# Decays and dt in attention's PSUM bank behind turned hn, turned x in a score bank, VectorE's normalising between the layer norm's halves: two attention layers around a Mamba-2 block on eight cores

## The chip, the cores and the metric

The kernel runs on the 8 cores of one Trainium2 chip, each with its own share of the work and no traffic between cores. The metric is device time of the slowest core, in microseconds (us). The profiled execution shows one core, the slowest (core 4). The engines of a core are TensorE (PE; PEld is its weight load), VectorE (DVE), ScalarE (ACT), GpSimd (POOL) and SyncE (SP), each with an instruction queue that runs in order and waits on semaphores.

## The reference

Input x is (4, 1024, 256), the context (4, 77, 256), everything float32. Three parts follow one another:

```python
# 1: cross attention, 16 heads of 64, and a layer norm
probs = softmax(where(mask, -inf, (x@Wq+bq) @ (ctx@Wk+bk).T / 8))
x = layer_norm(x + (probs @ (ctx@Wv+bv)) @ Wo + bo) * gamma + beta            # h
# 2: Mamba-2 block with residual
z, xBC, dt = split(rms(x) @ in_proj); dt = softplus(dt + dt_bias)
xh, Bm, Cm = split(silu(conv_b + causal_conv4(xBC)))
state = state * exp(dt * A) + dt * xh (outer) Bm;  y = state . Cm + D_skip * xh
x = x + rms(y * silu(z)) @ out_proj
# 3: cross attention, 8 heads of 32, with residual, on layer_norm(x)
out = x + softmax(q @ k.T / sqrt(32)) @ v @ Wo
```

## The kernel before

Each core takes one batch element's half of 512 tokens as 4 full tiles of 128 (tiles 4 to 7), and ahead of them the 4 tiles of the sequence's first half (0 to 3), for which only the state has to be carried; cores that own the first half run them with the state cleared at tile 4. Carried tiles need attention, the layer norm, hn, B and x of the conv, and the state; full tiles also z, C, the mix inside the tile, the output projection and the second attention.

After a prologue that folds the weights, all engines run the same software pipeline, written out by hand. `run_steps(iterations, steps)` goes through rounds i; in round i it runs each step of the engine's list for tile t = i - lag, in the order of the list. Rounds 0, 1 (within the prologue), 2 to 8 (REST) use `steps`, rounds 9 to 12 (LAST) `last_steps`. Each engine has its own lists, and their order is its queue's order. A step waits for the semaphores of what it reads, and also for the readers of the PSUM bank it writes.

What goes round, for tile t:

- Round t: TensorE scores0 (L1113) writes three groups of heads into PSUM banks 0, 1 and 2; VectorE takes maxima and subtracts (s0_shift, L841), ScalarE takes exps, VectorE sums (s0_sums, L862) and multiplies all 1232 columns by the reciprocals (s0_norm, L871, the instruction of L874).
- Round t+1: TensorE turn_probs0 (L1150), which waits for s0_norm; ScalarE p0_move; attend0 (L1194) accumulates in bank 5. VectorE y0_add (L784) and y0_scale (L794, the first half of the layer norm); ScalarE y0_square (L598) makes the variance; GpSimd y0_scale (L439) two one-column instructions (L435, and the pow of L437); VectorE y0_norm (L799, the second half) waits for the pow.
- Round t+2: ScalarE h_square, GpSimd h_scale, VectorE hn_norm (L835), TensorE turn_hn (L1143, bank 5), ScalarE hn_move (L655), then the projections: project_bc (L1164), project_dt (L1184), project_in (L1172: x channels, and z for full tiles), ScalarE conv_in_bc, dt_exps, conv_in_x (L675: one copy and four bias moves), gate_tanh; VectorE dt_in, dt_first, the convolutions of x (L926: 12 small instructions with the rest of softplus between them), gate_in; GpSimd conv_bc (L505).
- Round t+3: TensorE turn_x (L1222), decays (L1232), turn_b, decays_between (L1290), inherit; ScalarE decay (L628), x_move for full or x_weigh (L608, eight instructions) for carried tiles, seg_exps; GpSimd x_weight, x_dt, x_tail; VectorE causal (L823), mix.
- Round t+4: TensorE mix, add_state, turn_u (L1281), project_out; ScalarE u_move (L690), u_square; VectorE next_state, gate, x2_add, xn_norm. Round t+5: the second attention.

Banks: 0, 1, 2 scores; 3 and 4 turned probabilities; 5 attention's accumulator, turned hn and turned u; 6 x projection, turned x and the state's addend; 7 B, C, z. Bank 2 also holds y, dt, the decays and C.B (`dt_ps`, `cs_ps`, `g_ps`), so project_dt and decays wait for the scores' readers.

TensorE's main list, which sets the order around the change (the other engines' stand in the diff below):

```python
steps = [(turn_xn, 5), (mix, 4), (scores0, 0), (turn_probs0, 1), (turn_hn, 2), (add_state, 4),
         (project_bc, 2), (project_dt, 2), (turn_u, 4), (project_in, 2), (attend0, 1), (turn_x, 3), (decays, 3), (turn_b, 3),
         (project_out, 4), (decays_between, 3), (inherit, 3)]
```

## Time and profile before

| | |
|---|---|
| median of 3 runs | 279.76 us (279.2 to 281.88) |
| the profiled execution | 280.51 us; span of its slowest core 278.7 us |
| spans of the eight cores | 269.8 to 278.7 us |
| busy in the span | TensorE 238.0 us (85%), VectorE 200.4 (72%), ScalarE 118.9 (43%), GpSimd 106.3 (38%) |
| mean granted TensorE clock, by core | 0.907 to 0.955 |

The span is cut by TensorE's turn_hn, which runs once a round: it starts at 72.21, 88.76, 108.87, 126.40, 144.03, 163.82, 188.60 and 213.94 us in rounds 2 to 9 of core 4. What comes before is loading and prologue; the last output row is added at 276.14. Rows of the timeline give start, duration, engine, line, instruction and tile, and in brackets the idle time of the engine just before it with what ended it. Bank tiles are all named `ps`; `sc` are the scores, `st` the one-column statistics, `hg` and `h` the layer norm's two halves, `wk` and `wv` hold the gate and y in the main part.

### The profile page before, as it was taken

What the parts mean: (1) busy time and instruction counts of PE and PEld (TensorE: products, weight loads), DVE (VectorE), ACT (ScalarE), POOL (GpSimd) and SP (SyncE); (2) the same over time, 40 slices, a digit from 0 to 9 for tenths busy, and PEclk for the clock granted to TensorE, in tenths of its full rate; (3) what the DMA queues carried; (4) which work ended last, traced back from release to release, by engine and by line L of the source; (5) the groups of instructions that cost most, each with busy time, mean ns of one, the idle gap of its engine ahead of it and who ended that gap; (6) DMA issues with size and microseconds to landing.
All of it is one profiled execution on the core that took longest, in us unless ns stands there. A gap on an engine that the chain in (4) does not pass through costs nothing. (4 is left out here: it accounts for less than half of the span.)

```text
span 278.7 us, 3789 instructions; the slowest of 8 cores (269.8 to 278.7 us)
## 1 busy us (share of the span) xinstructions
PE 238.0 (85%) x1153; PEld 183.2 (66%) x1153; DVE 200.4 (72%) x501; ACT 118.9 (43%) x332; POOL 106.3 (38%) x172
## 2 busy tenths in 40 slices
PE   5499959989895997998979969679958989599895
PEld 3498758667773875857757657368826767377683
DVE  5046891257897867989989899884985699865651
ACT  1006310142635545657558456417533644252521
POOL 9100400011343304534455367195668446533200
PEclk9658986999999599999999999968995999979999
DMA  5999500010101001000010000000000000000000
GB/s 100 286 276 300 174 1 0 2 39 1 39 2 39 1 0 40 2 14 25 4 39 1 18 3 0 19 0 4 0 0 0 4 1 0 19 0 22 0 21 19
DMA packets 10660, 10.56 MB, mean 38 GB/s; under 512 B 1808, under 2 KB 10000, under 8 KB 10640
## 3 DMA queue, kind: packets, MB, share of 16 engines
q1 hardware_dynamic: 10208, 9.87, 12.2%
...
q8 instruction: 10, 0.16, 0.2%
q14 instruction: 10, 0.08, 0.1%
HBM read 9.79 MB, written 0.52 MB: 37 GB/s over the span
## 5 line engine op out<-in xcount | busy, mean ns | idle before, releaser
L1139 PE MATMUL ps<-vo,pT 128*128 128x256 f32 (+1 forms) x200 | 47.9, 388 | 1.0 <-ACT pT L563 1.0
L1139 PEld LDWEIGHTS ps<-vo,pT 128*128 128x128 f32 (+1 forms) x200 | 37.6, 195 | 8.5 <-issue 4.0
L934 DVE SCALAR_TENSOR_TENSOR xbc<-raw,cols,xbc 128x128 f32<-128x128 f32 x96 | 37.9, 410 | 1.1 <-ACT xbc L667 1.1
L1122 PE MATMUL ps<-qk,xT 128*128 128x462 f32 (+1 forms) x96 | 37.1, 509 | 0.6 <-DVE qk L983 0.6
L1160 PEld LDWEIGHTS ps<-hnT,w_in 128*128 128x128 f32 x180 | 23.7, 208 | 6.5 <-ACT hnT L658 5.3
L1160 PE MATMUL ps<-hnT,w_in 128*128 128x128 f32 x180 | 25.6, 296 | 1.7 <-ACT hnT L658 1.4
L557 ACT ACTIVATE sc<-sc 128x462 f32<-128x462 f32 (+1 forms) x32 | 16.4, 527 | 24.8 <-DVE sc L759 24.3
L1122 PEld LDWEIGHTS ps<-qk,xT 128*128 128x128 f32 x96 | 18.0, 191 | 13.3 <-issue 11.0
L435 POOL TENSOR_SCALAR st<-st 128x1 f32<-128x1 f32 x24 | 5.8, 243 | 53.9 <-ACT junk L600 31.3
L513 POOL TENSOR_TENSOR bc_part<-raw,cols 128x128 f32<-128x128 f32 (+1 forms) x24 | 13.4, 557 | 20.3 <-ACT xbc L667 19.1
L759 DVE TENSOR_TENSOR sc<-ps,mx 128x462 f32<-128x462 f32 (+1 forms) x32 | 17.9, 559 | 2.3
L516 POOL TENSOR_TENSOR xbc<-xbc,bc_part 128x128 f32<-128x128 f32 (+1 forms) x24 | 18.6, 777 | 1.9
L753 DVE TENSOR_REDUCE mx<-ps 128x6 f32<-128x462 f32 (+1 forms) x32 | 17.6, 550 | 1.8 <-PE ps L1126 1.0
L667 ACT ACTIVATE xbc<-raw,cols 128x128 f32<-128x128 f32 x44 | 18.7, 484 | 0.5
L520 POOL TENSOR_TENSOR xb<-xb,rv 128x256 f32<-128x256 f32 x8 | 5.9, 734 | 32.9 <-DMA xb<-in_x 32.9
L563 ACT COPY pT<-ps 128x512 f32<-128x512 f32 (+1 forms) x28 | 12.8, 489 | 8.2 <-PE ps L1132 8.1
L1132 PE MATMUL ps<-ident,sc 128*128 128x128 f32 (+1 forms) x100 | 15.3, 286 | 0.8 <-DVE vo L983 0.5
L1132 PEld LDWEIGHTS ps<-ident,sc 128*128 128x128 f32 (+1 forms) x100 | 12.3, 146 | 5.3 <-issue 2.7
L437 POOL TENSOR_TENSOR st<-st,mhalf 128x1 f32<-128x1 f32 x24 | 13.2, 549 | 2.0
L874 DVE TENSOR_TENSOR sc<-sc,sm 128x1232 f32<-128x1232 f32 x8 | 13.4, 1670 | 0.1
L1109 PE MATMUL ps<-wo,vz 128*128 128x256 f32 (+1 forms) x34 | 10.6, 487 | 2.9 <-DVE vz L1043 2.9
L1266 PE MATMUL ps<-wqT,seg 128*128 128x64 f32 x64 | 11.0, 345 | 2.1 <-DVE seg L832 2.1
...
## 6 DMA issues: line engine op xcount, KB each, us to landing
...
```

The costliest lines, as they stand in the source:

```text
L513: pool.tensor_tensor(bc_part[:, 0:c - JB, :], raw[:, JB:c, k - 1:k - 1 + P], cw[:, JB:c, k - 1:k].to_broadcast([P, c - JB, P]), ALU.mult). ...
L516: pool.tensor_tensor(x, x, bc_part[:, 0:c - JB, :], ALU.add).then_inc(bc_tap[k], 1)
L557: return act.activation(sc[:, h0 * SK:h1 * SK], sc[:, h0 * SK:h1 * SK], ACT.Exp)
L667: e = act.activation(xbc[:, t % 3, j, :], raw[:, j, HALO:], ACT.Identity, bias=cb[:, j:j + 1], scale=cw[:, j, HALO:TAPS])
L753: dve.tensor_reduce(mx[:, h0:h1], ps[g][:, 0:(h1 - h0) * SK].rearrange("p (h k) -> p h k", k=SK), axis=AX_X, op=ALU.max).then_inc(mxs[g], 1)
L759: dve.tensor_tensor(sc[:, h0 * SK:h1 * SK].rearrange("p (h k) -> p h k", k=SK), ps[g][:, 0:(h1 - h0) * SK].rearrange("p (h k) -> p h k", k ...
L874: dve.tensor_tensor(s, s, sm0[:, :].unsqueeze(2).to_broadcast([P, H0, SK]), ALU.mult).then_inc(s0_prob, 1)
L934: i = dve.scalar_tensor_tensor(x, raw[:, j, k - 1:k - 1 + P], cw[:, j, k - 1:k], x, ALU.mult, ALU.add)
L1122: pe.matmul(ps[g][:, 0:w], xT[:, k, :], qk0[:, k, h0 * SK:h0 * SK + w], start=(k == 0), stop=False)
L1132: m = pe.transpose(dst[0:rows, i * P:(i + 1) * P], sc[:, k * P:k * P + rows], ident[:, :])
L1139: m = pe.matmul(acc, pT[0:rows, k, :], vo[0:rows, k * D:(k + 1) * D], start=(k == 0), stop=(k == len(kts) - 1))
L1160: m = pe.matmul(ps[6 + g][:, c:c + P], w_in[:, k, DI + j * P:DI + (j + 1) * P], hnT[:, k, :], start=(k == 0), stop=(k == KD - 1))
```

## The change

It moves steps in the lists and tiles in PSUM; no arithmetic is added or taken.

- The decays and dt (`cs_ps`, `dt_ps`) go from bank 2 to the free columns of bank 5, attention's. decays comes behind turn_hn and add_state, ahead of the projections, and takes new waits for bank 5's other users; ScalarE's decay comes behind hn_move. turn_hn, attend0, turn_u and attend1 wait for the readers of dt and decays.
- C.B leaves decays for a step of its own, cross, behind project_in; causal waits for it, not for decay's exp.
- Turned x of tiles 0 to 5 goes to bank 1, a score bank. turn_x comes ahead of project_in; on ScalarE x_move and x_weigh come ahead of u_move and conv_in_x; scores0 waits for them before group 1.
- In TensorE's main list turn_u comes behind project_in and cross.
- VectorE's s0_norm comes between y0_scale (and causal, x2_add) and y0_norm.
- GpSimd's x_weight comes ahead of conv_bc.

```diff
-        x_ps, z_ps, inter_ps = ps[6], ps[7], ps[7]
+        x_ps = [ps[1] if t < TILES - 2 else ps[6] for t in range(TILES)]
+        z_ps, inter_ps = ps[7], ps[7]
-        dt_ps = ps[2][:, 256:256 + HM]
-        cs_ps = ps[2][:, 0:2 * HM]
+        dt_ps = ps[5][:, D:D + HM]
+        cs_ps = ps[5][:, D + HM:D + 3 * HM]
@@ gpsimd
-                     (u_scale, 4), (conv_bc, 2), (x_weight, 3), (y0_scale, 1), (x_dt, 3), (x_tail, 3), (x2_scale, 4), (x_skip, 3)]
+                     (u_scale, 4), (x_weight, 3), (conv_bc, 2), (y0_scale, 1), (x_dt, 3), (x_tail, 3), (x2_scale, 4), (x_skip, 3)]
@@ scalar
-            steps = [(conv_silu, 3), (h_square, 2), (s0_exps_first, 0), (hn_move, 2), (s0_exps_rest, 0),
-                     (p0_move, 1), (conv_in_bc, 2), (dt_exps, 2), (u_move, 4), (conv_in_x, 2), (u_square, 4), (gate_tanh, 2),
-                     (p0_move_last, 1), (mask, -1), (x_move, 3), (decay, 3), (b_move, 3), (x_weigh, 3), (y0_square, 1), (x2_square, 4),
+            steps = [(conv_silu, 3), (h_square, 2), (s0_exps_first, 0), (hn_move, 2), (decay, 3), (s0_exps_rest, 0),
+                     (p0_move, 1), (conv_in_bc, 2), (dt_exps, 2), (x_move, 3), (x_weigh, 3), (u_move, 4), (conv_in_x, 2), (u_square, 4), (gate_tanh, 2),
+                     (p0_move_last, 1), (mask, -1), (b_move, 3), (y0_square, 1), (x2_square, 4),
                      (seg_exps, 3)]
...
+            last_steps = [(h_square, 2), (xn_move, 5), (conv_silu, 3), (hn_move, 2), (decay, 3), (u_square, 4), (conv_in_bc, 2), (dt_exps, 2), (conv_in_x, 2),
+                          (gate_tanh, 2), (u_move, 4), (s1_exps, 5), (x_move, 3), (b_move, 3),
@@ vector
             def causal(t):
-                dve.wait_ge(cs_exp, t + 1)
+                dve.wait_ge(g_done, full(t + 1))
...
-                     (next_state, 4), (bound_state, 3), (dt_in, 2), (s0_sums, 0), (dt_first, 2), (s0_norm, 0), (conv_x_first, 2),
-                     (gate_in, 2), (conv_x_rest, 2), (y0_add, 1), (y0_scale, 1), (causal, 3), (x2_add, 4), (y0_norm, 1), (mix, 3),
+                     (next_state, 4), (bound_state, 3), (dt_in, 2), (s0_sums, 0), (dt_first, 2), (conv_x_first, 2),
+                     (gate_in, 2), (conv_x_rest, 2), (y0_add, 1), (y0_scale, 1), (causal, 3), (x2_add, 4), (s0_norm, 0), (y0_norm, 1), (mix, 3),
@@ tensor
                     pe.wait_ge(s0_sub[g], t)
+                    if g == 1 and t > 3:
+                        pe.wait_ge(x_moved, t - 3)
                     if g == 2 and t > 3:
-                        pe.wait_ge(cs_exp, t - 3)
...
             def project_dt(t):
-                pe.wait_ge(s0_sub[2], upto(t + 3))
-                if t > 1:
-                    pe.wait_ge(cs_exp, t - 1)
-                    pe.wait_ge(gm_ready, full(t - 1))
-                pe.wait_ge(y_sum, full(t - 1))
+                pe.wait_ge(cs_exp, t)
...
             def turn_x(t):
                 pe.wait_ge(xbc_ready, t + 1)
-                pe.wait_ge(raw_moved[0], upto(t + 2))
-                pe.wait_ge(seg_exp[0], full(t))
-                pe.wait_ge(state_new, t)
+                if t < TILES - 2:
+                    pe.wait_ge(s0_sub[1], upto(t + 4))
+                else:
...
             def decays(t):
                 dt_a_t = dt_a[:, t % 2, 1, :]
                 pe.wait_ge(a_ready, t + 1)
-                pe.wait_ge(dt_step, 2 * upto(t + 2))
+                pe.wait_ge(hnT_ready, upto(t + 2))
                 pe.wait_ge(cs_exp, t)
+                pe.wait_ge(uT_ready, JX * full(t - 1))
+                pe.wait_ge(o_ready, full(t - 2))
+                pe.matmul(cs_ps[:, 0:HM], tri[:, :], dt_a_t, start=True, stop=True)
+                pe.matmul(cs_ps[:, HM:], after[:, :], dt_a_t, start=True, stop=True).then_inc(cs_done, 1)
+
+            def cross(t):
+                pe.wait_ge(xbc_ready, t + 1)
+                pe.wait_ge(s0_sub[2], upto(t + 4))
                 pe.wait_ge(gm_ready, full(t))
                 pe.wait_ge(y_sum, full(t))
+                pe.matmul(g_ps, xbc[:, t % 3, JB, :], xbc[:, t % 3, JC, :], start=True, stop=True).then_inc(g_done, 1)
...
-                     (project_bc, 2), (project_dt, 2), (turn_u, 4), (project_in, 2), (attend0, 1), (turn_x, 3), (decays, 3), (turn_b, 3),
+                     (decays, 3), (project_bc, 2), (project_dt, 2), (turn_x, 3), (project_in, 2), (cross, 3), (turn_u, 4), (attend0, 1), (turn_b, 3),
                      (project_out, 4), (decays_between, 3), (inherit, 3)]
...
-            last_steps = [(turn_xn, 5), (mix, 4), (turn_hn, 2), (add_state, 4), (project_bc, 2), (project_dt, 2),
-                          (project_in, 2), (scores1, 5), (turn_u, 4), (turn_x, 3), (decays, 3), (turn_b, 3),
+            last_steps = [(turn_xn, 5), (mix, 4), (turn_hn, 2), (add_state, 4), (decays, 3), (project_bc, 2), (project_dt, 2),
+                          (project_in, 2), (scores1, 5), (turn_u, 4), (turn_x, 3), (cross, 3), (turn_b, 3),
```

## Rows read from the trace of the kernel before

**Rows 1.** The page's head line

```profile
span 278.7 us, 3789 instructions; the slowest of 8 cores (269.8 to 278.7 us)
```

**Rows 2.** Waits: engine, line, released by: us in total, times, longest

```profile
PE ps L1147 <- DVE hn L838: 9.3, 5, 2.4
...
DVE h L802 <- POOL st L437: 10.3, 8, 3.4
```

**Rows 3.** Timeline, VectorE, round 5

```profile
132.90 1.65 DVE L874 TENSOR_TENSOR sc<-sc,sm 128x1232 f32<-128x1232 f32 x1
...
138.63 0.42 DVE L787 SCALAR_TENSOR_TENSOR h<-ps,xb 128x256 f32<-128x256 f32 x1
...
139.28 0.49 DVE L797 SCALAR_TENSOR_TENSOR hg<-h,st,rv 128x256 f32<-128x256 f32 x1
140.89 0.48 DVE L802 SCALAR_TENSOR_TENSOR h<-hg,st,rv 128x256 f32<-128x256 f32 x1 [1.12 <-POOL st L437]
```

**Rows 4.** One line's instructions (L874): ns min, median, max

```profile
L874 DVE TENSOR_TENSOR sc<-sc,sm x8: 1441/1646/1979, 36.8 to 171.7; 128x1232 f32<-128x1232 f32 x8
```

**Rows 5.** Timeline, GpSimd, round 5

```profile
139.96 0.19 POOL L435 TENSOR_SCALAR st<-st 128x1 f32<-128x1 f32 x1 [2.44 <-ACT junk L600]
140.23 0.55 POOL L437 TENSOR_TENSOR st<-st,mhalf 128x1 f32<-128x1 f32 x1
```

**Rows 6.** Timeline, VectorE and GpSimd, round 8

```profile
184.44 1.19 DVE L782 SCALAR_TENSOR_TENSOR xbc<-th,xbc 128x768 f32<-128x768 f32 x1
184.90 0.78 POOL L435 TENSOR_SCALAR st<-st 128x1 f32<-128x1 f32 x1
```

**Rows 7.** Timeline, ScalarE, round 5

```profile
130.63 0.19 ACT L680 ACTIVATE dts<-dts 128x8 f32<-128x8 f32 x1
...
131.89 1.65 ACT L667 ACTIVATE xbc<-raw,cols 128x128 f32<-128x128 f32 x4
...
137.26 1.75 ACT L617 ACTIVATE dbxt<-ps,ecs 128x64 f32<-128x64 f32 x8 [0.24 <-POOL ecs L473]
```

**Rows 8.** Timeline, TensorE, round 5

```profile
126.40 0.44 PE L1147 MATMUL ps<-ident,hn 128*128 128x128 f32 x2 [1.66 <-DVE hn L838]
...
135.61 0.60 PE L1229 MATMUL ps<-ident,xbc 128*128 128x128 f32 x4
136.05 0.29 PE L1242 MATMUL ps<-dt_a,tri 128*128 128x8 f32 x2
...
136.41 0.31 PE L1249 MATMUL ps<-ident,xbc 128*128 128x128 f32 x1
```

**Rows 9.** Timeline, TensorE, round 8

```profile
191.48 0.64 PE L1287 MATMUL ps<-ident,wv 128*128 128x128 f32 x4
191.95 1.95 PE L1160 MATMUL ps<-hnT,w_in 128*128 128x128 f32 x16
193.73 1.88 PE L1181 MATMUL ps<-w_in,hnT 128*128 128x512 f32 x4
```

**Rows 10.** Timeline, ScalarE and VectorE, round 8

```profile
192.66 1.11 ACT L693 ACTIVATE uT<-ps,cols 128x128 f32<-128x128 f32 x4
193.94 0.59 ACT L664 COPY raw<-ps 128x512 f32<-128x512 f32 x1 [0.17 <-PE ps L1160]
...
195.08 0.35 DVE L934 SCALAR_TENSOR_TENSOR xbc<-raw,cols,xbc 128x128 f32<-128x128 f32 x1 [1.08 <-ACT xbc L667]
...
202.77 0.41 DVE L787 SCALAR_TENSOR_TENSOR h<-ps,xb 128x256 f32<-128x256 f32 x1
```

**Rows 11.** The chain that ended last, round 10: start, us, what

```profile
244.46 0.23 PE ps L1242 x2
244.70 0.43 PE ps L1243 x2
```

**Rows 12.** Timeline, TensorE of core 6, round 6

```profile
140.91 1.88 PE L1220 MATMUL ps<-dbxt,b_tok 128*128 128x512 f32 x2
```

**Rows 13.** Timeline, TensorE of core 4, round 6

```profile
144.35 1.10 PE L1220 MATMUL ps<-dbxt,b_tok 128*128 128x512 f32 x2
```

More of the change, by code:

```diff
@@ L310, in build @@
         x2_eps, y0_eps, h_eps = sem("x2_eps"), sem("y0_eps"), sem("h_eps")
-        zeroed = sem("zeroed")
+        zeroed, g_done = sem("zeroed"), sem("g_done")
         mix_ready = [sem("mix_ready0"), sem("mix_ready1")]
@@ L605, in x_move @@
                 act.wait_ge(xd_ready, full(t))
-                act.copy(x_tok, x_ps[:, :]).then_inc(x_moved, 1)
+                act.copy(x_tok, x_ps[t][:, :]).then_inc(x_moved, 1)
             def x_weigh(t):
@@ L616, in x_weigh @@
                     of_head = slice(hd * DP, (hd + 1) * DP)
-                    e = act.activation(dbxt[:, of_head], x_ps[:, of_head], ACT.Copy, scale=ecs[:, t % 2, 3, hd:hd + 1])
+                    e = act.activation(dbxt[:, of_head], x_ps[t][:, of_head], ACT.Copy, scale=ecs[:, t % 2, 3, hd:hd + 1])
                 e.then_inc(x_moved, 1)
@@ L738, in _ @@
             run_steps(REST, steps, whole_only, carried_only)
-            last_steps = [(h_square, 2), (xn_move, 5), (conv_silu, 3), (hn_move, 2), (u_square, 4), (conv_in_bc, 2), (dt_exps, 2), (conv_in_x, 2),
-                          (gate_tanh, 2), (u_move, 4), (s1_exps, 5), (x_move, 3), (decay, 3), (b_move, 3),
+            last_steps = [(h_square, 2), (xn_move, 5), (conv_silu, 3), (hn_move, 2), (decay, 3), (u_square, 4), (conv_in_bc, 2), (dt_exps, 2), (conv_in_x, 2),
+                          (gate_tanh, 2), (u_move, 4), (s1_exps, 5), (x_move, 3), (b_move, 3),
                           (x2_square, 4), (seg_exps, 3), (p1_move, 5)]
@@ L1144, in turn_hn @@
                 pe.wait_ge(hn_ready, t + 1)
+                pe.wait_ge(dt_step, max(2 * t - 1, 0))
                 pe.wait_ge(uT_ready, JX * full(t - 2))
@@ L1195, in attend0 @@
                 pe.wait_ge(y0_ready, t)
+                pe.wait_ge(dt_step, max(2 * t - 1, 0))
+                pe.wait_ge(cs_exp, max(t - 1, 0))
                 pe.wait_ge(hnT_ready, t)
@@ L1223, in turn_x @@
                 pe.wait_ge(xbc_ready, t + 1)
-                pe.wait_ge(raw_moved[0], upto(t + 2))
-                pe.wait_ge(seg_exp[0], full(t))
-                pe.wait_ge(state_new, t)
+                if t < TILES - 2:
+                    pe.wait_ge(s0_sub[1], upto(t + 4))
+                else:
+                    pe.wait_ge(raw_moved[0], upto(t + 2))
+                    pe.wait_ge(seg_exp[0], full(t))
+                    pe.wait_ge(state_new, t)
                 pe.wait_ge(x_moved, t)
                 for k in range(DI // P):
-                    m = pe.transpose(x_ps[:, k * P:(k + 1) * P], xbc[:, t % 3, k, :], ident[:, :])
+                    m = pe.transpose(x_ps[t][:, k * P:(k + 1) * P], xbc[:, t % 3, k, :], ident[:, :])
                 m.then_inc(x_turned, 1)
@@ L1235, in decays @@
                 pe.wait_ge(a_ready, t + 1)
-                pe.wait_ge(dt_step, 2 * upto(t + 2))
+                pe.wait_ge(hnT_ready, upto(t + 2))
                 pe.wait_ge(cs_exp, t)
+                pe.wait_ge(uT_ready, JX * full(t - 1))
[5 more added lines that the diff above has]
+                pe.wait_ge(s0_sub[2], upto(t + 4))
                 pe.wait_ge(gm_ready, full(t))
                 pe.wait_ge(y_sum, full(t))
-                if t >= PRE:
-                    pe.matmul(g_ps, xbc[:, t % 3, JB, :], xbc[:, t % 3, JC, :], start=True, stop=True)
-                pe.matmul(cs_ps[:, 0:HM], tri[:, :], dt_a_t, start=True, stop=True)
-                pe.matmul(cs_ps[:, HM:], after[:, :], dt_a_t, start=True, stop=True).then_inc(cs_done, 1)
+                pe.matmul(g_ps, xbc[:, t % 3, JB, :], xbc[:, t % 3, JC, :], start=True, stop=True).then_inc(g_done, 1)
             def turn_b(t):
@@ L1276, in scores1 @@
                     pe.wait_ge(s1_sub[g], full(t))
+                    pe.wait_ge(x_moved, min(upto(t + 2), TILES - 2))
                     for k in range(KD):
@@ L1282, in turn_u @@
                 pe.wait_ge(yg_ready, full(t + 1))
+                pe.wait_ge(dt_step, 2 * upto(t + 3) - 1)
+                pe.wait_ge(cs_exp, upto(t + 2))
                 pe.wait_ge(y0_ready, upto(t + 3))
@@ L1321, in attend1 @@
             def attend1(t):
+                pe.wait_ge(cs_exp, upto(t + 3))
                 pe.wait_ge(uT_ready, JX * full(t + 2))
@@ L1327, in _ @@
             steps = [(turn_xn, 5), (mix, 4), (scores0, 0), (turn_probs0, 1), (turn_hn, 2), (add_state, 4),
-                     (project_bc, 2), (project_dt, 2), (turn_u, 4), (project_in, 2), (attend0, 1), (turn_x, 3), (decays, 3), (turn_b, 3),
+                     (decays, 3), (project_bc, 2), (project_dt, 2), (turn_x, 3), (project_in, 2), (cross, 3), (turn_u, 4), (attend0, 1), (turn_b, 3),
                      (project_out, 4), (decays_between, 3), (inherit, 3)]
-            whole_only = {inherit, turn_xn, mix, scores1, turn_u, decays_between, project_out, turn_probs1, attend1}
+            whole_only = {inherit, turn_xn, mix, cross, scores1, turn_u, decays_between, project_out, turn_probs1, attend1}
             early = steps.index((scores0, 0)) + 1
```

## The prediction

> **What bounds the kernel now.** I read the page's head first, then the table of waits, then the timeline round by round. A round is one pass of every engine's step list; round i starts scores of tile i, and I measure inside it from TensorE's turn_hn, T. The core shown spans 278.7 us [rows 1]. The reader is to see in the waits that TensorE stands mostly for hn, that is for VectorE, and that VectorE's longest idle is before y0_norm, for GpSimd's pow [rows 2]: 10.3 us in eight pieces. In the round with T = 126.40 that idle is 1.12 us [rows 3], and on either side of it VectorE runs without a pause: s0_norm, twelve convolutions, y0_add at 138.63, y0_scale, the idle, y0_norm at 140.89, then conv_out, a score shift and hn_norm, which frees TensorE. VectorE's in-order queue sets the round; TensorE is second with under 2 us idle. So each edit is priced by when y0_norm starts, 14.49 us after T here (140.89 - 126.40), and in the last rounds by the same queue's y0_add.
>
> **The rounds' edits on VectorE.** s0_norm leaves its place before the convolutions: 1.44 to 1.98 us, 1.65 in this round [rows 3, 4]. It goes behind y0_scale, where 1.12 us stood empty. Taken alone that looks like a gain of 1.1. Two things are in its way.
>
> *The GpSimd pair.* y0_norm needs two GpSimd instructions, the first at 139.96, 0.19 us after y0_scale's end at 139.77, then the pow, 0.55 us [rows 5]. s0_norm will start the moment y0_scale ends and reads two SBUF tiles. What such an instruction does to that GpSimd operation is in the trace: the same 1-column L435, median 0.19, took 0.78 from 184.90 and ended at 185.68, 0.05 after VectorE's conv_out (two SBUF inputs) ended at 185.63 [rows 6]. So it waits the VectorE instruction out. New gap, y0_scale's end to y0_norm: 1.40 (s0_norm alone, 1.44, less the overlapped start) + 0.05 + 0.09 to the pow + 0.55 + 0.10 = 2.19, against 1.12: **+1.07 a round**. The lower bound of this cost is s0_norm alone in the gap, 1.40 - 1.12 = +0.28; I take the upper, as rows 6 show the same instruction held. The Trainium skill, SBUF — State Buffer, section SBUF: two separate sides, says that the port pair of VectorE and GpSimd is an exclusive lock and that a VectorE instruction with two SBUF inputs holds it for its whole length against a GpSimd one that reads SBUF; by that rule a round costs the +1.07, by an even split of bandwidth it would cost little more than the +0.28, and the 0.78 row agrees with the rule.
>
> *ScalarE ahead of the convolutions.* The first convolution needs conv_in_x. In rounds 3 to 6 x_weigh, 1.75 us, now stands before it; before, it ran at 137.26 in ScalarE's idle [rows 7]. TensorE brings decays and turn_x ahead of the projections: decays 0.36, turn_x 0.44 [rows 8], so the x projection ends 0.8 later (T+5.64), but ScalarE is later still. Its queue: decay and the exps come 0.4 late, dt_exps ends at T+4.8 (before 4.42, 130.82 - 126.40), x_weigh to T+6.5, the 0.59 copy to T+7.0, four bias moves at 0.41 [rows 7] to T+8.7. VectorE would be free at T+6.9 (s0_norm's old start, 132.90, plus 0.4, since dt_in waits for the later project_dt); it starts convolving at T+7.6 and follows the moves. From the fourth convolution on it is at its own pace, 2.9 us to y0_add: T+11.7, before T+12.2. Gain 0.5 to 0.6, loss 1.07: **+0.5 in rounds 4 and 5**. TensorE's own order adds nothing: what moved ahead of attend0 is missing behind it, and scores start at the same T+10.2. The new waits are met in place: decays asks for hn's move, which project_bc behind it asks for anyway; project_dt asks for decay's exp (T+2.0, before T+2.5); GpSimd's x_weight, now ahead of conv_bc, asks for it too (conv_bc can't start before T+4.8). s0_norm is finished later, at T+14.2, and turn_probs0, with turn_hn queued behind it, comes to it at about T+14.9; were s0_norm 0.7 later still, hn would be next.
>
> The other rounds by the same steps. Round 1: y0_add already waits for attention, so only the +1.07 is left, of which TensorE hides 0.7: +0.35. Round 2 has no x_weigh: s0_norm's 1.6 less 1.07: -0.5. Round 3: before, x_weigh stood ahead of y0_square and made the longest wait for the pow, 3.4 [rows 2]; now that gap is 2.19, but its x projection comes 1.1 late (the granted clock is low there, which makes the 0.8 longer) and y0_add 0.6: about -0.5. Round 6: z projection and port contention as before, VectorE starts 1.0 earlier: +0.1. Round 7 (x_move, 0.6, in place of x_weigh): 1.3 earlier, 1.2 lost, as causal comes between: -0.1; the mix and the GpSimd chain behind it keep their times. Rounds 4 and 5 give +1.1. **Sum to round 8: +0.5.**
>
> **Round 8, the dear one.** It is the only pass of the main list with u_move. ScalarE keeps u_move before conv_in_x, but TensorE's turn_u goes from behind project_dt to behind turn_x, both projections and cross. Before: turn_u 191.48, uT moves 192.66 to 193.77, conv_in_x 193.94, first convolution 195.08, for which VectorE waits [rows 9, 10]. Now, on the same clock: the x projection starts 192.3 (191.48 + 0.36 + 0.44), takes 1.78 (193.73 - 191.95), z 1.7 (1.88 less the overlap with what follows) to 195.8, cross 0.22, turn_u done 196.6, u_move 1.11 to 197.75, conv_in_x at 197.7. **+3.8.** VectorE has no slack to hide it: convolutions, gate_in (behind u_square and gate_tanh), the other convolutions against GpSimd's conv_bc (itself behind u_scale, thus behind u_square), y0_add 202.77 [rows 10] -> 206.6. Everything after it in VectorE's and GpSimd's queues moves along: mix, x2, xn_norm, turn_xn. TensorE waits too: attend0 shares bank 5 and needs uT (197.8), 1.2 idle; hidden, since project_out and decays_between still end before y0_add. If VectorE had slack the bound from below would be 0; it was idle for ScalarE at 195.08, so I take all.
>
> **The last rounds.** cross stands alone and causal no longer waits for decay's exp: -0.1. In round 9 decays ahead of project_dt costs 0.3, most of it behind ScalarE's dt_exps: +0.1. In round 10 decays no longer stands between turn_u and project_out, on the chain that ends last: 0.23 + 0.43 = -0.66 [rows 11]. There decays waits for o_ready (bank 5) ahead of scores1, one us, absorbed by turn_u's wait for the gate. Conv_bc, x_weight and the waits for bank reuse cost nothing elsewhere: what they wait for is done over 1 us before. No DMA moves.
>
> **Sum.** +0.5 + 3.8 - 0.1 + 0.1 - 0.7 = **+3.6 us**. The profiled execution took 280.51 (span 278.7): 284.1 for it. It lies 0.75 above the median of the runs, 279.76, and so I predict 279.76 + 3.6 = **283.4 us**, 1.3% slower.
>
> **Rivals.**
> 1. *The pow isn't held up* (ends on the other side: not slower). GpSimd's two small instructions slip past s0_norm and y0_norm follows it. Then each of rounds 2 to 7 is 0.79 shorter (2.19 - 1.40), -4.7: 278.7. For it: the pow computes long on one column, and GpSimd was never seen to be held by this very instruction in this place. Against: rows 6. It decides from a gap of about 1.6 us downward (3.6/6 less each).
> 2. *Round 8's wait is hidden*: u_move before conv_in_x costs nothing, 279.6. For it: nothing but the chance that VectorE's work there is reordered by what it waits for; against: its 1.08 idle at 195.08 for ScalarE [rows 10].
> 3. *The clock.* TensorE's idle before hn is 1.66 in round 5 [rows 8] and grows by what a round grows, to about 2.3. In round 6 core 6 ran add_state at the lower of the clock's two levels, 1.88 where core 4 took 1.10 [rows 12, 13], though both had come through alike. That is 0.78, and I estimate 1.25 a round with part of the projection behind it. Falling in three rounds more: +3.7, 287.1. One more is in my range already.
> 4. *Less idle keeps the clock up* in round 3, whose idle before hn falls from 2.4 [rows 2] to 2.1: some 2.5 off, 281.
>
> **How the numbers follow.** Forecast 0.52, rival 1 0.16, rival 2 0.10, rival 3 0.14, rival 4 0.08. The forecast's own range is 282 to 285.5 (0.4 on each of the four dear rounds, 0.7 of clock in round 9). To leave out no more than 2 in 10 the range reaches to rival 1 and to rival 3: 278.5 to 287.2. A change under 1% can't be told from none here: the bounds are 277.0 and 282.6. Slower: 0.8 of the forecast, all of rival 3: 0.56. Same: the rest of the forecast, most of rivals 1, 2 and 4: 0.35. Faster: a quarter of rival 1, some of rivals 2 and 4: 0.09.
>
> **What would show it.** Right: L435 before y0_norm lasting about 1.3 us, the gap to y0_norm 2.2 in carried rounds; convolutions starting as ScalarE's moves land; round 8 with conv_in_x some 4 us after dt_exps and VectorE idle about 4 us there, for ScalarE. Wrong: L435 at 0.19 with s0_norm over it (rival 1), a round under 17.5 us, no new idle before the convolutions of round 8, or PE idle growing where the clock then falls.

## The result, and the profile after

The changed kernel takes 285.23 us (median of 4 runs, 284.7 to 293.13) where the kernel before takes 280.09 on the same chip (4 runs): a ratio of 1.0196, 95% interval 1.0153 to 1.0238. The prediction was 283.4 in a range of 278.5 to 287.2. The profiled execution took 285.57 us, core 3 the slowest. The run of 293.13 was a slow one, its cores 4 to 7 at a mean granted clock of 0.80 to 0.86, and the ratio leaves it out.

The page's head, and the groups of the convolution and of GpSimd's first pow instruction (busy time, mean ns | idle before, releaser). Line numbers have moved by one to ten: L803 is y0_norm, L798 y0_scale, L788 y0_add, L875 s0_norm, L436 and L438 the GpSimd pair, L935 the convolutions, L1150 turn_hn, L1299 turn_u.

```profile
span 283.9 us, 3797 instructions; the slowest of 8 cores (278.1 to 283.9 us)
...
L935 DVE SCALAR_TENSOR_TENSOR xbc<-raw,cols,xbc 128x128 f32<-128x128 f32 x96 | 36.1, 391 | 8.6 <-ACT xbc L668 8.6
L436 POOL TENSOR_SCALAR st<-st 128x1 f32<-128x1 f32 x24 | 13.2, 548 | 70.7 <-ACT junk L601 44.4
```

The waits of the changed kernel's core 3 (us in total, times, longest):

```profile
PE ps L1150 <- DVE hn L839: 10.2, 6, 2.5
...
DVE xbc L935 <- ACT xbc L668: 8.6, 7, 4.5
```

Three things are to be seen. The one-column L436 is busy 13.2 us in 24 pieces where L435 had 5.8: it is now held. The convolutions wait 8.6 us for ScalarE, 4.5 of it in one piece. TensorE's wait for hn is about what it was [rows 2].

**A carried round** (round 4, T = 105.59, timeline of ScalarE, VectorE and GpSimd: start, duration, and in brackets the idle time before):

```profile
110.08 1.73 ACT L618 ACTIVATE dbxt<-ps,ecs 128x64 f32<-128x64 f32 x8
...
112.85 0.43 DVE L935 SCALAR_TENSOR_TENSOR xbc<-raw,cols,xbc 128x128 f32<-128x128 f32 x1 [1.06 <-ACT xbc L668]
...
116.92 0.42 DVE L788 SCALAR_TENSOR_TENSOR h<-ps,xb 128x256 f32<-128x256 f32 x1
...
117.57 0.48 DVE L798 SCALAR_TENSOR_TENSOR hg<-h,st,rv 128x256 f32<-128x256 f32 x1
117.97 1.43 DVE L875 TENSOR_TENSOR sc<-sc,sm 128x1232 f32<-128x1232 f32 x1
120.19 0.48 DVE L803 SCALAR_TENSOR_TENSOR h<-hg,st,rv 128x256 f32<-128x256 f32 x1 [0.79 <-POOL st L438]
...
118.25 1.20 POOL L436 TENSOR_SCALAR st<-st 128x1 f32<-128x1 f32 x1 [5.12 <-ACT junk L601]
119.54 0.55 POOL L438 TENSOR_TENSOR st<-st,mhalf 128x1 f32<-128x1 f32 x1
```

s0_norm ends at 119.40 and L436 at 119.45. From y0_scale's end (118.05) to y0_norm are 2.14 us, against 1.12 before [rows 3] and 2.19 predicted. y0_add comes at T+11.33. In the same round of the kernel before it came at T+12.12, so the step gives 0.79 and takes 1.02.

**Round 8** (T = 189.61, timeline of TensorE, ScalarE and VectorE; the rows of before are rows 9 and 10):

```profile
190.04 1.91 PE L1221 MATMUL ps<-dbxt,b_tok 128*128 128x512 f32 x2
...
197.74 0.60 PE L1299 MATMUL ps<-ident,wv 128*128 128x128 f32 x4
...
198.38 1.14 ACT L694 ACTIVATE uT<-ps,cols 128x128 f32<-128x128 f32 x4 [3.08 <-PE ps L1299]
199.39 0.60 ACT L665 COPY raw<-ps 128x512 f32<-128x512 f32 x1
...
200.56 0.35 DVE L935 SCALAR_TENSOR_TENSOR xbc<-raw,cols,xbc 128x128 f32<-128x128 f32 x1 [4.49 <-ACT xbc L668]
208.23 0.41 DVE L788 SCALAR_TENSOR_TENSOR h<-ps,xb 128x256 f32<-128x256 f32 x1
```

y0_add is at T+18.62. Core 4 of before had it at T+14.17, but core 4 ran add_state of this round mostly at the higher clock (1.35 us). Core 1 of before ran it at the lower one, as here (T = 185.45):

```profile
185.87 1.91 PE L1220 MATMUL ps<-dbxt,b_tok 128*128 128x512 f32 x2
...
192.55 0.35 DVE L934 SCALAR_TENSOR_TENSOR xbc<-raw,cols,xbc 128x128 f32<-128x128 f32 x1 [1.08 <-ACT xbc L667]
...
200.24 0.41 DVE L787 SCALAR_TENSOR_TENSOR h<-ps,xb 128x256 f32<-128x256 f32 x1
```

That is T+14.79, and like against like the step costs 3.83 up to y0_add. The whole round, turn_hn to turn_hn, grew by 4.37 on these two cores (25.43 to 29.80): another 0.54 came behind y0_add, where the granted clock was 0.69 in the mean and 0.88 before.

**The rounds of all kernels.** Each figure is the time from one turn_hn to the next, the median over the eight cores of the profiled execution, read off the starts of turn_hn; "first" is the start of round 2's turn_hn, "tail" reaches from round 9's to the end of the span. e4 is the same kernel as e4b.

| kernel | first | 2 | 3 | 4 | 5 | 6 | 7 | 8 | tail | ratio to before |
|---|---|---|---|---|---|---|---|---|---|---|
| before | 68.7 | 16.55 | 19.60 | 17.53 | 17.63 | 20.72 | 24.90 | 25.38 | 65.28 | 1 |
| changed | 68.2 | 16.80 | 19.69 | 17.76 | 19.59 | 19.65 | 25.86 | 29.53 | 64.25 | 1.0196 |
| e1 s0_norm back | 67.8 | 16.56 | 18.53 | 17.45 | 17.88 | 21.16 | 24.74 | 30.03 | 62.63 | 1.0097 |
| e2 u_move late | 68.1 | 16.50 | 19.48 | 17.75 | 18.85 | 19.67 | 26.44 | 27.19 | 62.70 | 1.0095 |
| e3 both | 67.5 | 16.56 | 18.60 | 17.45 | 17.89 | 21.03 | 24.73 | 27.82 | 62.65 | 1.0030 |
| e7 turn_u early | 68.5 | 16.49 | 19.47 | 17.74 | 18.95 | 19.66 | 25.40 | 26.83 | 62.68 | 1.0074 |
| e8 e7, s0_norm back | 67.6 | 16.56 | 18.55 | 17.46 | 18.18 | 20.60 | 24.79 | 27.40 | 62.70 | 1.0011 |
| e11 x_weigh late | 68.2 | 16.51 | 19.77 | 17.06 | 17.48 | 19.66 | 25.64 | 29.76 | 63.48 | 1.0102 |
| e10 e8, turn_x, x_weigh late | 66.6 | 16.59 | 18.52 | 17.45 | 17.89 | 20.39 | 25.32 | 26.17 | 63.09 | 0.9972 |
| e12 e10, s0_norm late | 67.5 | 16.49 | 19.25 | 17.06 | 17.48 | 19.66 | 25.61 | 26.76 | 63.41 | 0.9964 |
| e4b before, s0_norm late | 68.5 | 17.35 | 19.12 | 17.30 | 17.21 | 19.38 | 24.58 | 25.37 | 64.80 | 0.9994 |
| e5 before + reduce | 68.8 | 16.76 | 19.56 | 17.65 | 18.54 | 19.91 | 25.00 | 25.43 | 65.90 | 1.0131 |
| e6 before + two inputs | 70.4 | 18.33 | 18.94 | 18.53 | 18.64 | 21.46 | 26.54 | 25.22 | 64.73 | 1.0240 |

Rounds 2 to 8 grow by 6.57 us in the changed kernel: 4.15 in round 8, 1.96 in round 5, 0.96 in round 7, -1.07 in round 6. The tail gives 1.03 back.

### The profile page after: what moved, and what is told of

It reads as the page before. It is cut to its first block and busy times, and to the rows that moved or that the text cites. A ratio compares the mean times of both kernels' runs of the same rounds, so it can differ in the third digit from the quotient of the medians.

```text
span 283.9 us, 3797 instructions; the slowest of 8 cores (278.1 to 283.9 us)
## 1 busy us (share of the span) xinstructions
PE 243.9 (86%) x1153; PEld 188.5 (66%) x1153; DVE 197.6 (70%) x501; ACT 117.9 (42%) x332; POOL 107.3 (38%) x172
## 5 line engine op out<-in xcount | busy, mean ns | idle before, releaser
L1141 PE MATMUL ps<-vo,pT 128*128 128x256 f32 (+1 forms) x200 | 47.1, 382 | 2.5 <-ACT uT L694 1.4
L1141 PEld LDWEIGHTS ps<-vo,pT 128*128 128x128 f32 (+1 forms) x200 | 36.4, 190 | 9.4 <-issue 4.7
L935 DVE SCALAR_TENSOR_TENSOR xbc<-raw,cols,xbc 128x128 f32<-128x128 f32 x96 | 36.1, 391 | 8.6 <-ACT xbc L668 8.6
L436 POOL TENSOR_SCALAR st<-st 128x1 f32<-128x1 f32 x24 | 13.2, 548 | 70.7 <-ACT junk L601 44.4
L1163 PE MATMUL ps<-hnT,w_in 128*128 128x128 f32 x180 | 30.0, 328 | 0.7 <-ACT hnT L659 0.7
L1163 PEld LDWEIGHTS ps<-hnT,w_in 128*128 128x128 f32 x180 | 27.9, 240 | 1.0 <-ACT hnT L659 1.0
L760 DVE TENSOR_TENSOR sc<-ps,mx 128x462 f32<-128x462 f32 (+1 forms) x32 | 17.9, 559 | 2.3
L514 POOL TENSOR_TENSOR bc_part<-raw,cols 128x128 f32<-128x128 f32 (+1 forms) x24 | 12.3, 511 | 18.5 <-ACT xbc L668 17.2
L517 POOL TENSOR_TENSOR xbc<-xbc,bc_part 128x128 f32<-128x128 f32 (+1 forms) x24 | 14.4, 600 | 1.9
L438 POOL TENSOR_TENSOR st<-st,mhalf 128x1 f32<-128x1 f32 x24 | 13.2, 552 | 2.0
L1275 PEld LDWEIGHTS ps<-wqT,seg 128*128 128x128 f32 x64 | 10.4, 255 | 4.1 <-issue 4.1
L1150 PE MATMUL ps<-ident,hn 128*128 128x128 f32 x16 | 4.2, 350 | 10.2 <-DVE hn L839 10.2
```

Source lines behind the costliest of these rows:

```text
L436: pool.tensor_scalar(dst, src, 1.0 / n, EPS, ALU.mult, ALU.add).then_inc(eps_done, 1)
L517: pool.tensor_tensor(x, x, bc_part[:, 0:c - JB, :], ALU.add).then_inc(bc_tap[k], 1)
L760: dve.tensor_tensor(sc[:, h0 * SK:h1 * SK].rearrange("p (h k) -> p h k", k=SK), ps[g][:, 0:(h1 - h0) * SK].rearrange("p (h k) -> p h k", k ...
L935: i = dve.scalar_tensor_tensor(x, raw[:, j, k - 1:k - 1 + P], cw[:, j, k - 1:k], x, ALU.mult, ALU.add)
L1141: m = pe.matmul(acc, pT[0:rows, k, :], vo[0:rows, k * D:(k + 1) * D], start=(k == 0), stop=(k == len(kts) - 1))
L1163: m = pe.matmul(ps[6 + g][:, c:c + P], w_in[:, k, DI + j * P:DI + (j + 1) * P], hnT[:, k, :], start=(k == 0), stop=(k == KD - 1))
```

## The experiments

All edits are to step lists. Ratios compare with runs of the kernel before on the same chip.

**e1, e2, e3: the two steps that the sum rested on, undone one by one and together.**

```diff
 e1, VectorE
-  (s0_sums, 0), (dt_first, 2), (conv_x_first, 2), ... (x2_add, 4), (s0_norm, 0), (y0_norm, 1)
+  (s0_sums, 0), (dt_first, 2), (s0_norm, 0), (conv_x_first, 2), ... (x2_add, 4), (y0_norm, 1)
 e2, ScalarE
-  (x_move, 3), (x_weigh, 3), (u_move, 4), (conv_in_x, 2)
+  (x_move, 3), (x_weigh, 3), (conv_in_x, 2), (u_move, 4)
```

> The changed kernel with VectorE's s0_norm back ahead of the convolutions; all else as changed. My theory (s0_norm holds up GpSimd's first small instruction, in the changed kernel 1.20 us instead of 0.19): that instruction is back at 0.19, the gap from y0_scale's end to y0_norm at 1.1 instead of 2.1, and s0_norm lies in rounds 3 to 6 partly where VectorE waits for ScalarE, so a round is some 0.5 shorter in rounds 3 to 6, 0.4 longer in round 2: 282 to 284 us, against 285.2 changed. Round 8 keeps VectorE's wait of about 4.5 us. Rival (the pow isn't what counts, the order is a gain): 286 or more.

Measured: 281.59 us, ratio 1.0097 [1.0065, 1.0129], and L436 is back at a mean of 243 ns. Just under the range.

> The changed kernel with one step moved: ScalarE's u_move behind conv_in_x (before u_square) in the main list. My theory (in round 8 conv_in_x is queued behind u_move, which waits for the later turn_u, and VectorE's queue has no slack): VectorE's wait of 4.5 us before round 8's convolutions falls to about 1.5, round 8 from 29.8 to about 26: 281 to 282 us. Rival (that wait is hidden elsewhere): within 0.5 us of the changed kernel's 285.2.

Measured: 281.54 us, 1.0095 [1.0065, 1.0126]. As expected in the total, but round 8 only fell to 27.2.

> Both: s0_norm back ahead of the convolutions, and u_move behind conv_in_x, all else as changed. If the two causes are separate and add, 278 to 280.5 us, that is the kernel before within 1%, and what is left of the change is worth nothing or little. If the clock (a third theory: TensorE's idle before turned hn, 2.2 to 2.3 us in the changed kernel, lets its clock fall in more rounds) was a cause of its own, the rounds that ran slow (5 and 7 in the profile of the changed kernel) are back at full clock here as the idle is below 2.

Measured: 280.3 us, 1.0030 [0.9995, 1.0065]: the two steps are the larger part of the loss. Round 8 still takes 27.8, while rounds 5 and 7 are back at 17.9 and 24.7, as they should be if the clock was a cause of its own; it now fell in round 6 (21.03). The timeline of VectorE (core 1, T = 185.82) shows where e2 and e3 stay late:

```profile
193.73 0.35 DVE L935 SCALAR_TENSOR_TENSOR xbc<-raw,cols,xbc 128x128 f32<-128x128 f32 x1 [1.09 <-ACT xbc L668]
...
197.23 0.69 DVE L965 SCALAR_TENSOR_TENSOR wk<-wk,ps 128x512 f32<-128x512 f32 x1 [1.92 <-ACT wk L685]
```

The convolutions start 3 us sooner, and then gate_in (L965) stands 1.92 us, for 0.66 before, for gate_tanh, which is queued on ScalarE behind u_square and u_move, and these behind turn_u. Moving the wait down ScalarE's queue moved a part of it to another reader.

**e4, e4b: s0_norm moved, on the kernel before.** The edit is e1's, the other way round.

> The kernel before with one part of the change: s0_norm between y0_scale and y0_norm. My theory: the convolutions start up to 1.65 earlier, but in rounds 4 to 6 y0_square is then held behind x_weigh on ScalarE (which still waits for decays behind attention), so most of it is lost; where it isn't (rounds 2 and 7), 1.6 won and 1.07 lost. 277.5 to 280 us, no change that can be told. Rival (GpSimd not held up): the gap never above 1.5, 276 to 277.5 us.

Measured: 281.4 us in the median of 4 runs, but these lie between 276.8 and 283.1, too far apart to decide. So again, with more runs:

> The kernel before with s0_norm alone moved between x2_add and y0_norm, again, as the first look at it left the verdict open. Convolutions can start up to 1.6 us earlier where ScalarE lets them, and the gap to y0_norm grows by 1.07. Theory: rounds 2 to 7 each 0.2 to 0.5 shorter than before at full clock (round 5 at 17.3), 277 to 279.5 where before takes 279.2. Rival: the clock, as TensorE's idle before hn grows or y0_norm is later; 281 or more.

Measured: 280.38 us, 0.9994 [0.9959, 1.0028], 0.9 above the range of the theory and below the rival's. Rounds 4 and 5 are 0.23 and 0.42 shorter, rounds 6 and 7 as well, but round 2 is 0.8 longer, and round 3 took 21.1 and 21.5 us on cores 3 and 6, which were the slowest, where no other core took over 19.7. So the gain that was expected did not come, and there is no difference in all. Why round 2 grew I have not followed. The timeline of ScalarE, GpSimd and VectorE (core 1, round 5) shows why the hold costs next to nothing here:

```profile
129.35 1.75 ACT L617 ACTIVATE dbxt<-ps,ecs 128x64 f32<-128x64 f32 x8
130.94 0.56 ACT L600 ACTIVATE junk<-h,st 128x256 bf16<-128x256 f32 x1
...
131.68 0.25 POOL L435 TENSOR_SCALAR st<-st 128x1 f32<-128x1 f32 x1 [2.14 <-ACT junk L600]
...
130.44 1.43 DVE L874 TENSOR_TENSOR sc<-sc,sm 128x1232 f32<-128x1232 f32 x1
132.66 0.48 DVE L802 SCALAR_TENSOR_TENSOR h<-hg,st,rv 128x256 f32<-128x256 f32 x1 [0.79 <-POOL st L437]
```

The gap is as long as in the changed kernel, but x_weigh, ahead of the square on ScalarE, fills it: L435 gets its input only when s0_norm is nearly over, takes 0.25 and ends 0.06 after it.

**e5, e6: the hold by itself.** The kernel before, with one instruction more in the gap.

```diff
-  (x2_add, 4), (y0_norm, 1)
+  (x2_add, 4), (gap, 0), (y0_norm, 1)
+  # e5: dve.tensor_reduce(gap_out, sc0[tile], axis=X, op=max)      one SBUF input
+  # e6: dve.tensor_tensor(gap_big, sc0[tile], sm0 (broadcast), mult)   two SBUF inputs
```

> The kernel before with one extra VectorE instruction in every round, a tensor_reduce over the tile's scores (one SBUF input, 8 outputs, about 1.45 us, like s0_norm in size), between x2_add and y0_norm, where VectorE stood idle 1.12 us for GpSimd; its result is used by nothing. It separates the length of what fills the gap from what it does to GpSimd. If an instruction with one SBUF input leaves GpSimd alone (my theory): L435 before y0_norm keeps its 0.2 us, the gap from y0_scale's end to y0_norm is 1.4 to 1.5 instead of 1.12, some +0.3 in each of rounds 2 to 6, 280.5 to 282 us in all on a chip where before takes 279.0. If every VectorE instruction of that length holds GpSimd's: L435 about 1.2, gap 2.1 to 2.2, and a time like that of the two-input twin, 284 or more.

> The twin of the last: in the same place a tensor_tensor (two SBUF inputs, the scores and their reciprocals, as s0_norm has) of about the same length into a scratch tile that nothing reads. s0_norm itself stays before the convolutions. If GpSimd's instruction waits two-input ones out (my theory): L435 before y0_norm about 1.2 us, gap 2.1 to 2.2, +1.03 a round in rounds 2 to 7 and some clock lost on top, 284 to 287 us. If the gap only costs what it is filled with: L435 0.2, gap 1.4, 280.5 to 282 like the one-input twin.

Measured: e5 283.27 us, 1.0131 [1.0071, 1.0191]; e6 286.45, 1.0240 [1.0196, 1.0284]. The timelines of core 5, round 5, VectorE and GpSimd, first e5:

```profile
139.97 1.43 DVE L879 TENSOR_REDUCE gap_out<-sc 128x16 f32<-128x1232 f32 x1
141.50 0.48 DVE L803 SCALAR_TENSOR_TENSOR h<-hg,st,rv 128x256 f32<-128x256 f32 x1
...
140.58 0.19 POOL L436 TENSOR_SCALAR st<-st 128x1 f32<-128x1 f32 x1 [2.24 <-ACT junk L601]
```

then e6:

```profile
140.63 1.44 DVE L879 TENSOR_TENSOR gap_big<-sc,sm 128x1232 f32<-128x1232 f32 x1
142.85 0.48 DVE L803 SCALAR_TENSOR_TENSOR h<-hg,st,rv 128x256 f32<-128x256 f32 x1 [0.79 <-POOL st L438]
...
140.91 1.20 POOL L436 TENSOR_SCALAR st<-st 128x1 f32<-128x1 f32 x1 [2.44 <-ACT junk L601]
```

VectorE's two instructions are equally long. Under the one with a single SBUF input the GpSimd instruction runs its 0.19 us and y0_norm follows at once; under the one with two it takes 1.20 and ends with it. The gap is 1.45 in e5 and 2.14 in e6, and round 4 is 0.12 longer than before in e5 and 1.00 in e6, all cores at the higher clock.

The twins differ in one thing more: e5 writes 16 columns, e6 1232. Two rows of the changed kernel's core 3 settle which counts, each a VectorE instruction that writes 512 columns to SBUF over the same GpSimd product of 8 columns. L861 has one input in SBUF and one in PSUM; L833 (its row holds two instructions, one behind the other) has both in SBUF.

```profile
107.57 0.68 DVE L861 TENSOR_TENSOR state<-state,ps 128x512 f32<-128x512 f32 x1
107.83 0.20 POOL L475 TENSOR_TENSOR ecs<-ecs 128x8 f32<-128x8 f32 x1
...
183.09 2.13 DVE L833 TENSOR_TENSOR seg<-seg,gm 128x512 f32<-128x512 f32 x2
184.03 0.65 POOL L465 TENSOR_TENSOR ecs<-ecs 128x8 f32<-128x8 f32 x1
```

GpSimd's takes 0.20 under the first and 0.65 under the second, so it is the second SBUF input and not what is written.

Both kernels cost more than round 4 alone says. e5, above its range, loses 0.9 in round 5 as the median of its cores, some of which spent part of the round at the lower clock, and 0.6 in the tail, which I have not followed. e6 is within its range.

**e7, e8: turn_u back ahead of turn_x.**

```diff
 TensorE
-  (project_dt, 2), (turn_x, 3), (project_in, 2), (cross, 3), (turn_u, 4), (attend0, 1)
+  (project_dt, 2), (turn_u, 4), (turn_x, 3), (project_in, 2), (cross, 3), (attend0, 1)
 ScalarE
-  (dt_exps, 2), (x_move, 3), (x_weigh, 3), (u_move, 4), (conv_in_x, 2)
+  (dt_exps, 2), (u_move, 4), (x_move, 3), (x_weigh, 3), (conv_in_x, 2)
 e8: and e1's
```

> The changed kernel with turn_u back where it was: on TensorE directly behind project_dt, ahead of turn_x, and on ScalarE u_move directly behind dt_exps, ahead of x_move. s0_norm stays late. Putting u_move alone behind conv_in_x left round 8 (turn_hn to turn_hn) at 27.2 us where before has 25.4, as gate_in then waited for a gate_tanh queued behind a u_move that waited for turn_u. If turn_u's place is the whole of round 8's loss (my theory): round 8 falls from 29.5 to 25.5 to 26, first convolution waiting about 1 us instead of 4.5, and the kernel comes to 280.5 to 282. If x_move (0.56) or the later z projection hold it as well: round 8 at 27 or more, 282.5 or more.

Measured: 281.57 us, 1.0074 [1.0044, 1.0104], inside the range; but round 8 is at 26.8, above the 25.5 to 26 expected, and the first convolution still waits 1.95. It can't be told from e2 by its time. Where the granted clock over the 8 us from round 8's turn_hn was alike (0.85 to 0.87), y0_add came at T+14.79 before, 18.62 in the changed kernel, 16.40 in e2 and 16.02 here: ScalarE's order alone gives 2.2 of the 3.8 back, turn_u's old place 2.6.

> Both dear parts undone at their root: the last kernel (turn_u and u_move early) with s0_norm back before the convolutions. What is left of the change: decays and project_dt in attention's bank, turn_x in a score bank and ahead of the projections, cross by itself. By my theory these are worth a little: rounds as in before or up to 1 us shorter in round 3, round 8 at 25.5, and a tail shorter by 2 us (0.66 of decays gone from the last chain, 1.3 because TensorE's idle before turn_u of round 10 falls from 3.2 to 1.2 and the clock stays up over project_out): 276.5 to 278.5 where before takes 279.0, faster than both kernels. If the rest of the change costs something of its own that the two dear parts cover: 279 to 281.

Measured: 279.56 us, 1.0011 [0.9984, 1.0039]: no different from before, and outside the range on the slow side: the rival, that the rest of the change has a cost of its own, is what came. Nor can it be told from e3. Round 8 keeps 2 us of loss. TensorE and VectorE there (core 1, T = 186.93):

```profile
190.37 0.51 PE L1190 MATMUL ps<-w_in,hnT 128*128 128x8 f32 x4
191.19 0.63 PE L1299 MATMUL ps<-ident,wv 128*128 128x128 f32 x4 [0.30 <-issue]
191.65 0.60 PE L1233 MATMUL ps<-ident,xbc 128*128 128x128 f32 x4
...
190.92 0.17 DVE L888 TENSOR_TENSOR dts<-ps,rv 128x8 f32<-128x8 f32 x1 [1.00 <-PE ps L1190]
...
195.22 0.35 DVE L935 SCALAR_TENSOR_TENSOR xbc<-raw,cols,xbc 128x128 f32<-128x128 f32 x1 [1.96 <-ACT xbc L668]
```

The first convolution is at T+8.29, 1.19 after core 1 of before: decays ahead of the projections 0.37, turn_x 0.44 (191.65 to 192.09), and 0.30 in which TensorE stands idle ahead of turn_u, together 1.11. That last is the price of the shared bank: turn_u writes bank 5 and waits for VectorE to read dt there (L888, which ends at 191.09; turn_u starts at 191.19). The row names no releaser, but the wait stands in the kernel and the times fit. The prediction had not counted it (there turn_u came late enough).

**e11, e10, e12: what x_weigh cost, and a better order.**

```diff
 e11, ScalarE
-  (dt_exps, 2), (x_move, 3), (x_weigh, 3), (u_move, 4), (conv_in_x, 2), (u_square, 4), (gate_tanh, 2), (p0_move_last, 1)
+  (dt_exps, 2), (u_move, 4), (conv_in_x, 2), (u_square, 4), (gate_tanh, 2), (x_move, 3), (x_weigh, 3), (p0_move_last, 1)
 e12: e11's, and TensorE
-  (project_dt, 2), (turn_x, 3), (project_in, 2), (cross, 3), (turn_u, 4), (attend0, 1)
+  (project_dt, 2), (turn_u, 4), (project_in, 2), (turn_x, 3), (cross, 3), (attend0, 1)
 e10: e12's and e1's
```

> The changed kernel with ScalarE's order alone altered: u_move ahead of conv_in_x as it is, x_move and x_weigh behind gate_tanh. TensorE's order and s0_norm as in the changed kernel. It prices x_weigh's 1.75 us ahead of the convolutions, which I had put at 1.2 of waiting (first convolution at turn_hn + 7.6 instead of + 6.4). Theory: rounds 4 and 5 fall from 17.75 to 16.9 to 17.3 at full clock, the wait of the first convolution for ScalarE (1.06) gone; round 8 keeps its 29; 280 to 283 in all. If instead the convolutions are paced by GpSimd or TensorE's x projection, the rounds stay at 17.7. If the scores' wait for x_weigh shows, they grow.

Measured: 281.85 us, 1.0102 [1.0047, 1.0158], inside the range. Round 4 is 0.70 shorter than in the changed kernel, and round 5 is 17.48 on all eight cores, where the changed kernel had 17.9 on three, 18.9 on one and 20.3 on four. No core's clock fell in rounds 4 to 6 here. So x_weigh in its new place, with the falls that went with it, cost about 0.9% by the ratios' middles, nearly as much as s0_norm's move (the intervals of e11 and of the changed kernel just touch).

> A candidate that should beat both kernels: the changed kernel with s0_norm back before the convolutions, turn_u directly behind project_dt and turn_x behind project_in on TensorE, and on ScalarE u_move directly behind dt_exps and x_move and x_weigh behind gate_tanh. It keeps from the change decays and project_dt in attention's bank and turn_x in a score bank. In the last such kernel, with turn_x still ahead of project_in, round 8's first convolution came 1.19 us later than before: decays 0.37, turn_x 0.44, and 0.30 in which turn_u waited for VectorE to read dt out of the shared bank. Theory: with turn_x out of the way round 8 is 26.1 instead of 26.6, rounds 4 and 5 fall from 17.45 to about 17.2 as the convolutions no longer wait for x_weigh, the shorter tail stays (62.7): 275.5 to 278 where before takes 279.2. Rival: x_weigh, now landing on the scores that share its bank (turn_x holds bank 1 until it is read), holds the second score product by 1 us or more in every round: 279 to 282.

Measured: 278.62 us, 0.9972 [0.9947, 0.9997], barely faster than before and above the range of 275.5 to 278. Round 8 is at 26.2 as expected, still 0.8 over before; rounds 4 and 5 stayed at 17.45 and 17.89, since with s0_norm early VectorE is busy until then anyway.

> The candidate that came out at 0.997 of before (turn_u behind project_dt, turn_x behind project_in, u_move early, x_move and x_weigh behind gate_tanh), but with s0_norm in the change's place, between x2_add and y0_norm. It tells whether s0_norm's new place pays once nothing else stands in the convolutions' way. Theory: with y0_square early on ScalarE the pow is held by s0_norm (L436 about 1.2 us, gap to y0_norm 2.14), and what s0_norm frees ahead of the convolutions is 1.4 to 1.6 less the wait for conv_in_x: rounds 4, 5 and 6 0.4 to 0.7 shorter than with s0_norm early (17.0, 17.4, 19.7 against 17.45, 17.9, 20.4), round 3 some 1 us longer (the wait for ScalarE's moves at the lower clock there, 19.7 against 18.5), round 8 at 26.2 as it has no s0_norm: 277.5 to 279.5, the same as with s0_norm early. Rival: the shorter idle before hn keeps the clock up as well, 276 to 277.5.

Measured: 278.62 us, 0.9964 [0.9922, 1.0006], inside the range. Rounds 4, 5 and 6 took 17.06, 17.48 and 19.66 where 17.0, 17.4 and 19.7 were expected. It can't be told from e10, nor quite from before.

## Why the prediction was right or wrong

**The pow is held, +1.07 a round.** Right, and rival 1 is out. The gap is 2.14 where 2.19 was worked out. e5 against e6 shows that the length doesn't do it, and the rows of L861 and L833 that the columns written don't: it is the second SBUF input. In round 1, where +0.35 was put down, the time from y0_add to the next turn_hn went from 5.34 to 5.70 on all cores. The Trainium skill, SBUF — State Buffer, section SBUF: two separate sides, says that a VectorE instruction with two SBUF inputs keeps the shared ports for its whole length from a GpSimd one that reads SBUF; 1.20 under two inputs and 0.19 under one agree with it.

**ScalarE ahead of the convolutions, gain of 0.5 to 0.6 only.** Right in kind, a little too dear. dt_exps ended at T+4.6, x_weigh at T+6.2, and the convolutions began at T+7.3 instead of T+7.6, so y0_add gained 0.79. Round 4 grew by 0.23 instead of 0.5 at the higher clock, round 5 by the same (17.86 against 17.63). e11 shows what stands behind it: without x_weigh there the two rounds would have been 0.5 and 0.2 shorter than before.

**Round 8, +3.8.** Right: 3.83 at y0_add between cores at the same clock (4.37 for the whole round), with the one idle time before turn_u's readers where it was put (3.08 on ScalarE, 4.49 on VectorE, 1.43 on TensorE before attend0, for which 1.2 was said). Rival 2 is out: VectorE hid nothing. Either remedy, u_move down ScalarE's queue (e2) or turn_u back on TensorE (e7), gives back only a part.

**The clock: the step that failed.** The prediction gave rival 3 0.14, and kept its own sum free of it but for the range. In the traces TensorE's idle before hn reached 2.2, near the 2.3 that was foreseen, on five cores in round 5 and on the other three in round 6, and the granted clock fell around it on seven of the eight. On three cores it had fallen in round 4 already, at an idle of 1.48. Core 3 of the changed kernel, round 5, and core 1 of e11, the same round, timeline of TensorE:

```profile
123.34 0.44 PE L1150 MATMUL ps<-ident,hn 128*128 128x128 f32 x2 [2.22 <-DVE hn L839]
123.66 2.04 PE L1221 MATMUL ps<-dbxt,b_tok 128*128 128x512 f32 x2
```

```profile
121.96 0.44 PE L1150 MATMUL ps<-ident,hn 128*128 128x128 f32 x2 [1.04 <-DVE hn L839]
122.28 1.10 PE L1221 MATMUL ps<-dbxt,b_tok 128*128 128x512 f32 x2
```

add_state takes 2.04 at the lower level (1.2 GHz) and 1.10 at the higher (2.4 GHz). Cores 3, 5, 6 and 7, granted 0.57 of the clock over the 8 us from turn_hn, took 20.3 us in round 5 where cores 0, 1 and 4, at 1.00, took 17.9: a fall cost 2.5 here, twice the 1.25 estimated from add_state and part of the projection. Core 2, at 0.79, took 18.9. Cores 0, 1 and 4 had paid in round 4 (0.79, 0.79 and 0.61; 18.3, 18.3 and 19.5 us where the others took 17.75), and cores 0 and 4 paid again in round 6. On core 3 project_dt starts at T+4.72 and attention's products at T+8.50, where in round 4, at the higher level, they start at T+2.17 and T+4.79. The median core lost 1.96 in round 5 and 0.96 in round 7, and won 1.07 in round 6, where five cores of before had fallen. The net of the three is 1.85, where 0.5 was predicted for them (+0.5, +0.1 and -0.1). Between cores at the higher clock they differ by only +0.23, -0.14 and -0.25 (17.86, 19.65 and 24.53 against 17.63, 19.79 and 24.78), so all of it is the clock's.

Put together, rounds 2 to 8 and the tail grew by 5.5 us where 3.2 was put down for them: some 1.3 from rounds 5 to 7, 1.3 from rounds 2 and 3, 0.35 from round 8, and round 4 and the tail give 0.65 back. That 283.4 came within 0.7% of the 285.23 rests on the large term, round 8, being right; the clock and rounds 2 and 3 both erred to the same side.

**Rounds 2 and 3.** Off by 0.75 and 0.6, the second mis-sized term: -0.5 and -0.5 were put down, +0.25 and +0.09 came. What holds round 2, whose best core gained 0.07, I have not followed. e1 has 16.56 and 18.53 there, so s0_norm's move costs in round 3 about 1.2 us. e11 and e10, core 1 of each, show it: the x projection runs partly at the lower clock there, the first convolution starts at T+8.87 with s0_norm late (after 1.00 idle for ScalarE) and at T+9.19 with it early, y0_add at T+13.1 in both, and y0_norm at T+16.40 and T+15.38. s0_norm had filled a wait, and taking it away from there gained nothing against the 1.02 of hold.

**The last rounds.** -0.66 was said, and -1.03 came as the median; cores 2, 4 and 7 took 62.7, 2.1 less than core 4 of before. Besides decays' 0.66, the clock: round 10 in before (core 4), and in the changed kernel (core 2), timeline of TensorE.

```profile
243.13 0.66 PE L1287 MATMUL ps<-ident,wv 128*128 128x128 f32 x4 [3.20 <-DVE wv L883]
...
244.98 3.32 PE L1307 MATMUL ps<-w_out,uT 128*128 128x256 f32 x8
```

```profile
244.53 0.66 PE L1299 MATMUL ps<-ident,wv 128*128 128x128 f32 x4 [1.19 <-DVE wv L884]
245.74 1.97 PE L1319 MATMUL ps<-w_out,uT 128*128 128x256 f32 x8
```

With decays ahead of scores1 the idle before turn_u is shorter (1.2 or 1.95, for 3.20), and the output projection then ran in 1.97 on some cores instead of 3.3.

**How the parts add.** By the ratios' middles s0_norm's place is worth 1.0% in the changed kernel (to e1), 0.65% with u_move late (e2 to e3), 0.6% with turn_u early (e7 to e8), and nothing once x_weigh and turn_x are out of the convolutions' way (e12 to e10) or on the kernel before (e4b). The step isn't dear in itself. In round 4 it brings y0_add forward by 1.40 us for 1.02 of hold where x_weigh is out of the way (T+12.04 in e10, 10.64 in e12), but by 0.71 only in the changed kernel (12.04 in e1, 11.33), whose other half, x_weigh ahead of conv_in_x, took the rest.
